# Graph attention block on one core: layer 2's features scaled ahead of the mask copies in two steps

## What was changed

In steps 1 and 2 ScalarE scales layer 2's features (`scale2`) directly behind the exponentials of layer 2's scores. The four mask copies and the factors of head 1 follow it there. In all other steps the order is as before.

```diff
+            def scale2(s):
+
+                act.wait_ge(r_made[1], s.back.n + 1)
+                for c in range(NC):
+                    nc.scalar.activation(xl2[:, c, 0:DIM], xl2[:, c, 0:DIM], ACT.Copy,
+                                         scale=xl2[:, c, DIM:DIM + 1]).then_inc(y2_made, 1)
+
...
                 if s.late:
                     leaky_out(s.late, 0)
+                if s.front and s.back and not s.late:
+                    scale2(s)
                 if s.front and s.back:
                     mask_turned(s, 0)
                     mask_turned(s, 1)
                     spread_exp(s, 1)
                 if s.late and s.t != BATCHES:
                     leaky_out(s.late, 1)
-                if s.back:
-                    act.wait_ge(r_made[1], s.back.n + 1)
-                    for c in range(NC):
-                        nc.scalar.activation(xl2[:, c, 0:DIM], xl2[:, c, 0:DIM], ACT.Copy,
-                                             scale=xl2[:, c, DIM:DIM + 1]).then_inc(y2_made, 1)
+                if s.back and (s.late or not s.front):
+                    scale2(s)
                 if s.front:
                     spread_exp(s, 2)
```

## The computation

```python
def gat_layer(x, mask, W, a_src, a_dst, bias, concat):
    xl = (x @ W).reshape(B, N, H, F)
    asrc = jnp.einsum('bnhf,hf->bnh', xl, a_src)
    adst = jnp.einsum('bnhf,hf->bnh', xl, a_dst)
    e = jax.nn.leaky_relu(asrc[:, :, None, :] + adst[:, None, :, :], 0.2)
    e = jnp.where(mask[..., None], e, -1e9)
    attn = jax.nn.softmax(e, axis=1)
    out = jnp.einsum('bsdh,bshf->bdhf', attn, xl)
    ...                              # heads side by side, or their mean
    return out + bias

h = relu(layernorm(x))
h1 = elu(gat_layer(h, mask, W1, att_src1, att_dst1, b1, concat=True))     # layer 1, 4 heads of 128
x = x + gat_layer(h1, mask, W2, att_src2, att_dst2, b2, concat=False)     # layer 2, 1 head of 256
h = relu(layernorm(x))
x = x + leaky(softmax over the nodes(leaky(s_i + s_j), adj) @ (h @ W))    # layer 3
```

## The kernel as it stood

| what | value |
|---|---|
| median of 3 runs | 839.04 us (836.92 to 840.61) |
| profiled execution, its own time | 837.82 us |
| span of the profile | 835.7 us |
| TensorE matmuls busy | 812.9 us, 97% |
| VectorE busy | 659.1 us, 79% |
| ScalarE busy | 577.0 us, 69% |
| GpSimd busy | 362.6 us, 43% |
| mean granted TensorE clock | 0.993 of full speed |

### One profiled run, no edit

How to read it: one execution, slowest core, us unless ns; L and a number is a source line. 1 busy time by engine, 2 the same in 40 slices (tenths; PEclk the granted TensorE clock), 3 DMA queues, 4 the chain that set the end, 5 groups by cost and what they waited for, 6 DMA issues and landing times.

```text
span 835.7 us, 16769 instructions
## 1 busy us (share of the span) xinstructions
PE 812.9 (97%) x6119; PEld 769.9 (92%) x6119; DVE 659.1 (79%) x1769; ACT 577.0 (69%) x1226; POOL 362.6 (43%) x373
## 2 busy tenths in 40 slices
PE   8898979999999999999999999999999999999997
PEld 8897969999999999999999999999999999999986
DVE  5857788796978879697887969788797978869664
ACT  3645758676877767677776778767677876765744
POOL 1642534436255443535444453544444454442420
PEclk9999999999999999999999999999999999999999
DMA  6221110311312031131213112111311312011001
GB/s 233 52 71 45 53 64 2 102 51 55 99 51 77 28 102 51 53 102 51 61 43 102 51 53 101 51 53 51 102 53 51 102 35 69 26 39 39 2 26 50
DMA packets 43920, 52.19 MB, mean 62 GB/s; under 512 B 10288, under 2 KB 27584, under 8 KB 43840
## 3 DMA queue, kind: packets, MB, share of 16 engines
q1 hardware_dynamic: 43840, 51.13, 18.8%
HBM read 42.61 MB, written 8.52 MB: 61 GB/s over the span
## 4 chain that ended last, share of the span: by engine, by line
PE 93%; DVE 4%; ACT 1%; issue 1%; DMA 0%; POOL 0%; DVEq 0%; ACTq 0%
PE sums L1253 41%; PE proj L1219 28%; PE sums L1292 12%; PE turn L1205 3%; PE turn L1270 3%; PE rows L1236 2%; PE turn L1339 2%; DVE prob L908 2%; PE rows L1228 1%; PE sums L1307 1%; DVE prob L952 0%; DMA x_in<-in_x 0%; DVE prob L962 0%; DVE elu L932 0%; DVE halves L836 0%
## 5 line engine op out<-in xcount | busy, mean ns | idle before, releaser
L1253 PE MATMUL sums<-y,prob 128*128 128x129 f32 x2048 | 243.3, 275 | 0.7 <-DVE prob L908 0.5
L1253 PEld LDWEIGHTS sums<-y,prob 128*128 128x128 f32 x2048 | 236.6, 192 | 2.6 <-DVE prob L908 1.1
L908 DVE SCALAR_TENSOR_TENSOR prob<-rows,r,mask 128x512 f32<-128x512 f32 x320 | 222.7, 744 | 8.7 <-PE rows L1236 8.7
L1219 PE MATMUL proj<-w,hT 128*128 128x264 f32 (+2 forms) x1152 | 153.8, 290 | 0.9 <-DVE w L780 0.6
L490 ACT COPY xl<-proj 128x258 f32<-128x258 f32 (+2 forms) x256 | 95.8, 375 | 77.6 <-PE proj L1219 75.8
L1219 PEld LDWEIGHTS proj<-w,hT 128*128 128x128 f32 x1152 | 144.6, 190 | 3.2 <-issue 1.2
L427 POOL TENSOR_TENSOR hT<-whole,hT 128x512 fp32r<-128x512 f32 x60 | 77.1, 1295 | 133.8 <-ACT hT L505 133.8
L427 POOL TENSOR_TENSOR h2T<-whole,h2T 128x512 fp32r<-128x512 f32 x64 | 89.6, 1400 | 98.0 <-ACT h2T L505 98.0
L1253 PE MATMUL sums<-xl,prob 128*128 128x257 f32 x512 | 119.1, 391 | 5.9 <-ACT xl L679 3.1
L1253 PEld LDWEIGHTS sums<-xl,prob 128*128 128x128 f32 x512 | 97.8, 194 | 23.8 <-issue 6.3
L1292 PE MATMUL sums<-xl,prob 128*128 128x256 f32 x480 | 110.5, 378 | 0.0
(11 more groups left out here) (109 smaller groups left out, 1067.1 us busy)
## 6 DMA issues: line engine op xcount, KB each, us to landing
adj_in<-in_adj SPq DMA_DIRECT2D x16, 1024.0 KB, 5.0
reach_row<-reach_dram SPq DMA_DIRECT2D x60, 256.0 KB, 3.7
x_in<-in_x SPq DMA_DIRECT2D x16, 512.0 KB, 3.7
out_x<-o SPq DMA_DIRECT2D x15, 512.0 KB, 3.0
prob<-in_L_gnn_W SPq DMA_DIRECT2D x1, 512.0 KB, 4.4
xl<-in_L_gnn_W SPq DMA_DIRECT2D x1, 512.0 KB, 7.5
out_x<-prob SPq DMA_DIRECT2D x2, 256.0 KB, 2.1
xl<-in_L_gnn_W SPq DMA_DIRECT2D x1, 256.0 KB, 7.6
```

The lines of the kernel that those rows point to most:

```text
L908: nc.vector.scalar_tensor_tensor(out=into[:, c, :], in0=rows_b[k][:], scalar=sc.r[:, c, i:i + 1], in1=mask[b.slot][:, c, :], op0=ALU.max, ...
L1219: last = nc.tensor.matmul(proj_b[b][:, 0:n], parts[a][:, k, c * P:(c + 1) * P], w[v][k], start=(k == 0 and a == 0 and v == 0), stop=(k == ...
L1253: last = nc.tensor.matmul(sums_b[k][:, j * n:(j + 1) * n], weight[:, c, d * P:(d + 1) * P], y(c), start=(c == 0), stop=(c == NC - 1))
```

## Timing with the edit

Change in run time: +0.3%.

The changed kernel took 841.52 us, the median of 18 runs (840.15 to 842.16), against 838.55 us for the kernel before (836.92 to 840.61). The ratio is 1.003, with a 95% interval of 1.0022 to 1.0037: slower by 0.30%, 1.8 to 3.1 us. The two medians lie 2.97 us apart, which is inside that interval; the ratio itself makes 2.5 us.

A forecast was written before the change was run, and what follows sets the result against it. The kernel was taken as bounded by TensorE (97% busy), which waits at layer 2's sums in the two changed steps. The terms -0.2 + 0.8 + 0.9 = +1.5 us gave 840.4 us, range 838.0 to 842.9.

The forecast's parts named there:

- its sum of 1.5 us: Whole kernel: -0.2 us for step 1, +0.8 us VectorE's later start and +0.9 us half clock in step 2.
- VectorE's delay: Head 1's weights: scaling ahead of their factors starts VectorE some 0.8 us later in step 2; layer_out 0.5 us later in step 1.
- The gain that is lost: Step 2, layer 2's sums: the first two end earlier, by about 122.5, but the third still waits for its bank, until 126.8.
- Step 1 as a gain: Step 1, layer 2's sums: full clock kept, third sum starts near 75.0 for 75.2, a gain of 0.2 us.
- The half clock in step 2: Step 2, last two sums: after TensorE idles from 122.5 to 126.8 they run partly at half clock, another 0.9 us.

## Afterwards

### Why the prediction was right, and where its sum was short

The kernel became 0.30% slower (838.55 to 841.52 us, 1.8 to 3.1 us by the interval). The forecast was 840.4 us, within 838.0 to 842.9 us, most likely within half a per cent of the kernel before. It held, and its mechanism was seen in the trace; its sum of 1.5 us was below the measured 1.8 to 3.1 us. The forecast started from 839.04 us, the median of the first three runs, which lies 0.5 us above the later 838.55.

**The main cause.** Layer 2's four sums use two banks in turn, and the third cannot start until VectorE has emptied the bank of the first. VectorE gets to that only behind head 1's weights, which need factors that ScalarE writes. The change puts 1.70 us of scaling ahead of those factors. VectorE then waits for them, 0.83 us in step 2 of the pipeline and 0.48 us in step 1, where it had waited for nothing. In step 2 the third sum comes 0.92 us later by it, counted from a mark inside the trace, the row in which VectorE finds the largest of layer 2's scores. The earlier start of the first sum is worth nothing, since the third waits for VectorE either way. It even has a price: what was a wait ahead of the first two sums is now a longer one ahead of the last two, and a half clock behind it adds its full cost. Of the 2.01 us that step 2 lost in the profile, 0.94 us is VectorE's delay and 1.08 us the half clock.

With the factors put ahead of the scaling, VectorE started head 1's weights where it had in the old order, 6.16 us behind the mark for 7.07 us in the changed kernel, and the third sum 11.25 us behind it, as before the change. The time was that of the kernel before (ratio 1.0002, 0.9991 to 1.0012), but by an offset: in its profile step 1 was 1.11 us shorter without a half clock, and step 2 1.37 us longer with one. With TensorE also kept busy in step 2's wait, by transposes that nothing reads, step 2 took 46.63 us, as in the old order, and the kernel was 0.12% faster than the kernel before (ratio 0.9988, 0.9978 to 0.9998).

**The gain that is lost: right.** The forecast said that the first sum would run early and the third would not. In step 2 the idle time before the first sum went from 3.12 to 0.89 us, and that before the third rose to 3.87 us. The forecast had 4.3 us there; the first two sums took longer than it thought, 4.67 us. With the change in step 2 alone the kernel took 1.0027 times the time before; with it in step 1 alone 0.9991 times.

**VectorE's delay: right.** The forecast had 0.8 us in step 2 and 0.5 us in step 1. At full clock the new order of step 2 took 47.54 us (the change in step 2 alone) where the old took 46.60 (the change in step 1 alone): 0.94 us. In step 1 it was 50.66 us against 50.05 with the old order and the clock held: 0.61 us.

**Step 1 as a gain: the sign right, the size too small.** The forecast had 0.2 us, from a half clock that would go away there; the profiled executions show 0.51 us (51.17 to 50.66). It is the difference of 1.12 us of half clock escaped and the 0.61 us. The forecast took VectorE's whole delay off the gain, but against the kernel before VectorE freed the bank only 0.25 us later in step 1, since in the old order it had stood 0.23 us there waiting for the first sum at half speed. The clock stayed at 1.00 in step 1 in all five profiles with the scaling moved there, and fell in both with the old order and no added work.

**The half clock in step 2: the term that was mis-sized.** The forecast had 0.9 us for it. In the profile of the changed kernel the granted clock was 0.50 behind the wait of 3.87 us, that is 1.2 GHz for 2.4, and the last two sums took 5.14 us for 3.74. That made 1.08 us of interval (48.62 for 47.54), close to the forecast. Over many runs it may weigh more: with TensorE kept busy in the wait the ratio of the changed kernel fell from 1.0030 to 1.0012, about 1.5 us, though the two intervals leave room for 0.4 to 2.6 us (an estimate). In one execution of the change in step 2 alone the clock did not fall behind that same wait, so it is an amount that differs between executions. The Trainium skill says in "TensorE: Matmul & The Clock Gate", Part 1, that at a kernel's start the number of matmuls at the low clock differs from run to run of the same kernel. The profiles here show a like spread for the fall behind a wait: 0.50 in the profile of the changed kernel and 1.00 in that of the change in step 2 alone, behind the same 3.87 us. The old order was nearly immune to it in step 2: with a half clock 46.61 us, without 46.60, because the half-speed sums there ran in time in which TensorE would have waited for VectorE anyway.

**Where luck came in.** In the two profiles the steps add up to 1.50 us (2.01 less 0.51), the very sum of the forecast. That is an offset: the gain was 0.3 us larger than forecast, and the two losses in step 2 together 0.3 us larger.

**What stays open.** The two steps of the two profiled executions account for 1.50 us, the interval of the ratio asks for 1.8 us at least, and the ratio itself for 2.5 us. Behind step 2 the profiles differ by 0.23 us (674.32 to 674.55), and all other profiles show 674.32 to 674.40 there. The start, ahead of step 1's mark, took 62.50 to 65.35 us in the eight profiles, with the same work and by how often the clock fell in it: 62.50 us with no fall, 63.60 to 64.19 with one, 64.47 to 64.81 with two, and 65.35 with one of twice the length and a second. Of the 18 runs of the changed kernel the 7 with a mean clock of 0.993 or 0.994 took 840.15 to 841.23 us, the 11 with 0.991 or 0.992 took 841.35 to 842.16. That fits one more stretch of half clock in most executions than the profiled one had, but where it falls was not seen. Also unexplained: the old order with the clock held was no faster than without (ratio 1.0004, 0.9995 to 1.0013), though its steps were 1.13 us shorter in the profile, while the order with the factors first and the clock held, 1.11 us shorter there, was faster (0.9988). So about 1 us of a ratio cannot be assigned to the two steps here.

### What to carry to other kernels

Before work is moved forward on an engine, look at what it is put ahead of, and at when another engine needs that. The cost is the time moved less the time by which the displaced work had been early: here 1.70 us were moved, and VectorE waited 0.83 us. A wait that is taken away is a gain only up to the next wait of the same engine; where that one is set by a third engine, as here by the release of a bank, nothing is left, and the idle time comes back in one longer piece. Look too at what follows a wait: a half clock cost 0.01 us where a further wait hid it, and 1.08 us where none did. Compare such small changes between marks inside the trace, with the clock of each stretch beside them, since the start of the kernel alone varied by 2.9 us between executions.

### What was not expected of the hardware

The same wait is followed by a half clock in one execution and not in another. Behind an idle time of 3.12 us the granted clock fell to 0.50 in the kernel before, about 1 us after the sums had begun, and stayed at 1.00 behind the same 3.12 us with the change in step 1 alone:

```profile
119.02 3.71 PE L1259 MATMUL sums<-xl,prob 128*128 128x257 f32 x16 [3.12 <-ACT xl L589]
```

```profile
118.00:119.00 1.00, 0.00 (x0) 0.01 (x1) 0.96 (x3) 1.00 (x3) 0.00 (x0) 1.00 0.00 0
119.00:120.00 1.00, 0.98 (x5) 0.84 (x6) 1.00 (x4) 1.00 (x4) 0.00 (x0) 1.00 0.00 0
120.00:121.00 1.00, 1.00 (x6) 0.89 (x5) 1.00 (x3) 1.00 (x3) 0.00 (x0) 1.00 0.00 0
```

With 24 turns of the identity, 2.78 us of work that nothing reads, in a wait of 3.87 us the clock stayed at 1.00, with 1.25 us of the wait left. That the turns did it is borne out by the mean clock over the runs, 0.994 to 0.999 with them for 0.991 to 0.994 without.
